# Token routing rearranged, and the pacing of the tail's gathers replaced, in a fused attention and mixture-of-experts kernel

**Profile.** How to read it: one execution, slowest core, us unless ns; L and a number is a source line. 1 busy time by engine, 2 the same in 40 slices (tenths; PEclk the granted TensorE clock), 3 DMA queues, 4 the chain that set the end, 5 groups by cost and what they waited for, 6 DMA issues and landing times.

```text
span 443.3 us, 11174 instructions
## 1 busy us (share of the span) xinstructions
PE 359.0 (81%) x3670; PEld 292.7 (66%) x3670; DVE 327.0 (74%) x811; ACT 246.4 (56%) x552; POOL 261.9 (59%) x287
## 2 busy tenths in 40 slices
PE   5926395599999999999999999992699979947346
PEld 3413163588889999999999999942366746635124
DVE  2899997699998776777777777602898948638841
ACT  3576385588986778666666667752364413413100
POOL 0087104766666665555556557048888888888840
PEclk9976555699999999999999999997699967986687
DMA  7999872359888665666556656384334333334321
GB/s 232 306 258 306 292 254 80 97 141 210 203 153 250 215 181 168 178 179 178 178 176 181 178 173 194 112 258 126 94 94 120 109 107 106 95 107 119 106 85 47
DMA packets 53738, 73.64 MB, mean 166 GB/s; under 512 B 17461, under 2 KB 42071, under 8 KB 53687
## 3 DMA queue, kind: packets, MB, share of 16 engines
q1 hardware_dynamic: 37984, 38.78, 29.0%
q0 software_dynamic: 10704, 31.32, 25.8%
q10 hardware_dynamic: 4999, 2.88, 2.4%
HBM read 49.75 MB, written 21.10 MB: 160 GB/s over the span
## 4 chain that ended last, share of the span: by engine, by line
PE 44%; DVE 20%; POOL 20%; issue 8%; ACT 3%; DMA 3%; ACTq 0%; POOLq 0%; DVEq 0%
PE ps L1050 16%; PE ps L1067 15%; POOL W L462 11%; DVE W L794 5%; PE ps L1026 5%; POOL GR L462 5%; POOL TR L462 3%; PE ps L1014 2%; DVE XR L699 2%; DVE TR L822 2%; PE ps L1149 2%; DMA W<-y_dram,row_of 1%; PE ps L1095 1%; PE ps L946 1%; DVE XR L771 1%
## 5 line engine op out<-in xcount | busy, mean ns | idle before, releaser
L451 POOL DMA_INDIRECT XR<-xs_dram,token_of x100 | 102.7, 1027 | 79.7 <-issue 40.5
L1050 PE MATMUL ps<-TR,W 128*88 128x128 f16 x1524 | 107.4, 220 | 0.6 <-DVE TR L813 0.6
L1067 PE MATMUL ps<-W,TR 88*128 x762 | 104.0, 272 | 3.2 <-DVE TR L822 3.0
L1050 PEld LDWEIGHTS ps<-TR,W 128*88 x1524 | 101.3, 121 | 2.3 <-DVE TR L813 0.9
L576 ACT ACTIVATE TR<-ps,b1s 88x128 f32<-88x128 f32 x254 | 78.6, 360 | 26.2 <-PE ps L1050 25.4
L462 POOL DMA_INDIRECT W<-y_dram,row_of x56 | 61.1, 1091 | 28.6 <-DMA y_dram<-XR 15.6
L1067 PEld LDWEIGHTS ps<-W,TR 88*128 88x128 f16 x762 | 68.9, 97 | 11.7 <-issue 2.8
L813 DVE COPY TR<-ps 128x512 f16<-128x512 f16 x127 | 53.2, 419 | 27.9 <-PE ps L1026 27.5
L586 ACT ACTIVATE XR<-ps,XR 128x256 f32<-128x256 f32 x100 | 47.4, 474 | 24.4 <-PE ps L1067 22.7
L822 DVE TENSOR_TENSOR TR<-TR 88x256 f16<-88x256 f32 x127 | 54.9, 432 | 4.3
L1026 PE MATMUL ps<-ch,XR 128*128 128x128 f16 x400 | 39.5, 222 | 10.2 <-DVE TR L813 5.3
(11 more groups left out here) (153 smaller groups left out, 560.3 us busy)
## 6 DMA issues: line engine op xcount, KB each, us to landing
y_dram<-XR SPq DMA_DIRECT2D x127, 128.0 KB
W<-in_w SPq DMA_DIRECT2D x30, 352.0 KB
XR<-in_x SPq DMA_DIRECT2D x4, 512.0 KB, 8.0
xs_dram<-SR ACTq DMA_DIRECT2D x1, 2048.0 KB, 29.9
W<-in_x SPq DMA_DIRECT2D x1, 2048.0 KB, 9.0
out<-W SPq DMA_DIRECT2D x16, 128.0 KB
XR<-xs_dram,token_of POOLq DMA_INDIRECT x100, 3.3
GR<-in_w SPq DMA_DIRECT2D x3, 352.0 KB, 18.5
```

The costliest lines, as they stand in the source:

```text
L451: eng.indirect_dma_start(out=xg[blk % XRING].bitcast(U16), out_offset=None, in_=xs_dram, in_offset=bass.IndirectOffsetOnAxis(ap=token_of[: ...
L1050: ins = eng.matmul(ps_h[blk % 3][:, m * P:(m + 1) * P], w1[m, k, part], xgT[:, r, x_part, :], start=(j == 0), stop=(j == 3 * KD - 1))
L1067: ins = eng.matmul(ps_y[blk % 3], h[:, r, m, :], w2[m, part], start=(j == 0), stop=(j == 5))
```

**Starting point.**

- time, median of 3 runs: 444.26 us (443.62 to 445.21)
- the profiled execution's own time: 445.08 us
- its span in the trace: 443.3 us
- mean granted TensorE clock: 0.877
- busy: TensorE, VectorE, GpSimd, ScalarE: 81%, 74%, 59%, 56%
- chain that ended last, by engine: TensorE 44%, VectorE 20%, GpSimd 20%, issue 8%
- start to the token lists (L788): 0 to 71.8 us
- blocks: to 290.7 us
- tail: from 290.7 to 443.3 us

**Task.**

```python
def attention(xn):                      # 16 heads of 16
    q, kv = (xn @ W_q.T).reshape(B, S, H, hd), (xn @ W_kv.T).reshape(B, S, H, hd)
    qf, kvf = l2_normalize(fft(q)), l2_normalize(fft(kv))
    return ifft(qf * cumsum(kvf, axis=1)).real.reshape(B, S, D) @ W_o.T

def experts(flat):                      # 32 routed experts, top 6, 2 shared; hidden 176
    probs = softmax(flat @ router_w + router_b)
    topk_p, topk_i = top_k(probs, 6); topk_p /= topk_p.sum(-1, keepdims=True)
    gates = zeros((T, 32)).at[arange(T)[:, None], topk_i].add(topk_p)
    shared = sum(relu(flat @ sw1[i] + sb1[i]) @ sw2[i] + sb2[i] for i in range(2)) / 2
    return shared + sum(gates[:, e:e+1] * (relu(flat @ rw1[e] + rb1[e]) @ rw2[e] + rb2[e]) for e in range(32))
```

**Change tried.** The first two weight steps are now split by TensorE and ScalarE (`unit_product`: the fp32 weights times the identity less a scaled identity times the high half, in PSUM), no longer by GpSimd. GpSimd's subtraction for the tokens waits until all of them are normalised. Two weight steps fewer are split by VectorE ahead of the pipeline, and two more beside it, at closer intervals. Five products of small weights stand behind the counts in place of three, and VectorE's part of them comes ahead of the token lists. SyncE holds back the loads of the weight steps from 9 on until the gates are in DRAM. In the tail the memsets are gone, and ahead of 21 gathers GpSimd waits for counts of TensorE.

```diff
-        POOL_STEPS, SOON = 2, 6
-        N_EARLY = 4
-        LOW_AT = {1 + 8 * n // 3: SOON + n for n in range(NW - SOON)}
+        PE_STEPS, SOON = 2, 4
+        UNITS = 2 * GS * PE_STEPS
+        N_EARLY = 2
+        FIRST_LOADS = 9
+        LOW_AT = {1 + 23 * n // 10: SOON + n for n in range(NW - SOON)}
         HIGH_AT = {max(0, blk - 2): step for blk, step in LOW_AT.items()}
...
-            if step < POOL_STEPS:
-                eng.wait_ge(s_wp, 2 * (step + 1))
+            if step < PE_STEPS:
+                eng.wait_ge(s_ul, 2 * GS * (step + 1))
             else:
-                eng.wait_ge(s_wd, 2 * (step + 1 - POOL_STEPS))
+                eng.wait_ge(s_wd, 2 * (step + 1 - PE_STEPS))
...
-            return ps[2 + c // 2 % 2][:, c % 2 * D:(c % 2 + 1) * D]
+            return ps[(6, 2, 3, 4)[c // 2]][:, c % 2 * D:(c % 2 + 1) * D]
+
+        def unit(u):
+
+            step, part = divmod(u, 2 * GS)
+            raw, hi, lo = split(step)[part // GS]
+            rows, words = (P, KD * HID) if part < GS else (HC, 2 * D)
+            return ps[2 + u % 2][0:rows, 0:words], raw[:, part % GS, :], hi[:, part % GS, :], lo[:, part % GS, :]
...
-                weights(0)
+                for step in range(PE_STEPS):
+                    weights(step)
                 for dst, name in zip((*w_raw, f_mat, g_mat), ("wq", "wkv", "woT", "f_mat", "g_mat")):
                     eng.dma_start(dst, a[name]).then_inc(s_raw, 16)
-                for step in range(1, NW - 1):
+                for step in range(PE_STEPS, FIRST_LOADS):
+                    weights(step)
+                eng.wait_ge(s_gd, 16)
+                for step in range(FIRST_LOADS, NW - 1):
                     weights(step)
                 eng.wait_ge(s_csum, 1)
                 eng.wait_ge(s_ab, N_SMALL)
...
-                eng.wait_ge(s_log, 1)
-                eng.memset(again, 1.0).then_inc(s_again, 1)
-                eng.wait_ge(s_again, 1)
-                eng.memset(again.rearrange("p (e t) -> p e t", e=E)[:, :, 0], 0.0).then_inc(s_again, 1)
-
+                eng.wait_ge(s_xn, NT)
                 for g in range(B):
                     t = slice(g * TB, (g + 1) * TB)
                     eng.wait_ge(s_xh, g + 1)
                     eng.tensor_tensor(xs[:, t, 1, :], xn[:, t, :], xs[:, t, 0, :], ALU.subtract).then_inc(s_xs, TB)
-                def low(step):
-                    eng.wait_ge(s_wh, high_done(step))
-                    for raw, w_hi, w_lo in split(step):
-                        eng.tensor_tensor(w_lo, raw, w_hi, ALU.subtract).then_inc(s_wp, 1)
+                    if g == 0:
+                        eng.wait_ge(s_log, 1)
+                        eng.memset(again, 1.0).then_inc(s_again, 1)
+                        eng.wait_ge(s_again, 1)
+                        eng.memset(again.rearrange("p (e t) -> p e t", e=E)[:, :, 0], 0.0).then_inc(s_again, 1)
 
                 eng.wait_ge(s_exp, 2)
                 eng.tensor_tensor(gates[:, :, :], prb[:, :, :], mask, ALU.mult).then_inc(s_prod, 1)
-                for step in range(POOL_STEPS):
-                    low(step)
                 eng.wait_ge(s_rcp, 1)
...
+                def attention_heard(n):
+
+                    if n == 6:
+                        eng.wait_ge(s_sp, 4)
+                        eng.wait_ge(s_sh, 2)
+                    elif n == 9:
+                        eng.wait_ge(s_nm, 1)
+                    elif n == 20:
+                        eng.wait_ge(s_ex, 2)
+                    elif n == 23:
+                        eng.wait_ge(s_sh, SH)
+                    elif n == 26:
...
+                    elif n == 57:
+                        eng.wait_ge(s_ex, 6)
+                    elif n == 60:
+                        eng.wait_ge(s_o, 7)
+                        eng.wait_ge(s_sh, 3 * SH)
+                    elif n == 63:
+                        eng.wait_ge(s_sp, 16)
+                    elif n == 66:
+                        eng.wait_ge(s_o, 8)
+                        eng.wait_ge(s_sh, 3 * SH + 2)
...
                 for t in range(NT):
                     r = t % ROWS
                     eng.wait_ge(s_sum, rows_added(t // ROWS - 1, r))
                     for k in range(TOPK):
+                        attention_heard(TOPK * t + k)
                         eng.indirect_dma_start(
                             out=rows[r][k], out_offset=None, in_=y_dram,
                             in_offset=bass.IndirectOffsetOnAxis(ap=row_of[:, t, k:k + 1], axis=0)).then_inc(s_r[r], 16)
-                        if k % 2 == 1:
-                            if t or k > 1:
-                                eng.wait_ge(s_pause, TOPK // 2 * t + k // 2)
-                            eng.memset(pause[:, :], 0.0).then_inc(s_pause, 1)
...
-                        if step < POOL_STEPS:
-                            eng.activation(raw, raw, ACT.Copy, scale=SC).then_inc(s_wh, 1)
+
+                def unit_high(u):
+                    if u % (2 * GS) == 0:
+                        eng.wait_ge(s_w[u // (2 * GS)], 32)
+                    _, raw, hi, _ = unit(u)
+                    eng.activation(hi, raw, ACT.Copy, scale=SC).then_inc(s_uh, 1)
+
+                def unit_low(u):
+                    psum, _, _, lo = unit(u)
+                    eng.wait_ge(s_up, u + 1)
+                    eng.activation(lo, psum, ACT.Copy, scale=SC).then_inc(s_ul, 1)
+
+                def units_split(some):
+                    for u in some:
+                        unit_high(u)
+                        if u >= 1:
+                            unit_low(u - 1)
...
                     eng.activation(xs[:, t, 0, :], xn[:, t, :], ACT.Copy).then_inc(s_xh, 1)
+                    if g == 0:
+                        eng.wait_ge(s_log, 1)
+                    if g < GS:
+                        units_split(range(2 * g, 2 * g + 2))
...
                 HALF = NT // 2
-                eng.wait_ge(s_log, 1)
-                high(0)
                 for c in range(N_EARLY):
                     small_high(c)
...
                               xs.rearrange("p t h d -> p t (h d)").bitcast(U16)).then_inc(s_xsd, 16)
-                high(1)
+                units_split(range(2 * GS, UNITS))
+                unit_low(UNITS - 1)
                 for c in range(N_EARLY, N_SMALL):
                     small_high(c)
-                high(2)
                 for t in range(NT):
                     tokens(t)
-                    if t == 6:
+                    if t == 2:
                         eng.wait_ge(s_gates, 1)
                         eng.activation(gates_s, gates[:, :, :], ACT.Copy, scale=1.0 / (SC * SC)).then_inc(s_gs, 1)
                         eng.wait_ge(s_gs, 1)
                         eng.dma_start(xs_dram[:, 2 * D:].rearrange("(t p) c -> p t c", p=P),
                                       gates_s.rearrange("p t e -> p (t e)").bitcast(U16).rearrange("p (t e) -> p t e", t=NT)
                                       ).then_inc(s_gd, 16)
-                for step in range(POOL_STEPS + 1, SOON):
+                for step in range(PE_STEPS, SOON):
                     high(step)
...
+                below = ps[1][:, :]
                 upto_et = upto.rearrange("p (e t) -> p e t", e=E)
                 eng.wait_ge(s_mask, 2)
-                own(eng.tensor_tensor_scan(upto, again, ps[7][:, :], 0.0, ALU.mult, ALU.add))
+                own(eng.tensor_tensor_scan(upto, again, upto, 0.0, ALU.mult, ALU.add))
...
-                own(eng.tensor_tensor(ps[6][:, :], pos, ps[6][:, :], ALU.add))
-                own(eng.scalar_tensor_tensor(rank, ps[6][:, :].rearrange("p (e t) -> p t e", e=E), 1.0, mask, ALU.add, ALU.mult))
+                eng.wait_ge(s_cnt, 2)
+                own(eng.tensor_tensor(below, pos, below, ALU.add))
+                own(eng.scalar_tensor_tensor(rank, below.rearrange("p (e t) -> p t e", e=E), 1.0, mask, ALU.add, ALU.mult))
...
                 eng.wait_ge(s_ebr, 1)
                 eng.tensor_copy(experts[:, :], ps[6][0:1, 0:TABLE]).then_inc(s_lists, 1)
+                for c in range(N_EARLY, N_SMALL):
+                    small_low(c)
                 eng.wait_ge(s_tab, NT * TOPK)
                 own(eng.tensor_scalar(unused, ps[7][:, 0:TABLE], 0.0, cf[:, C_TOKID:C_TOKID + 1], ALU.is_equal, ALU.mult))
                 eng.scalar_tensor_tensor(token_of[:, :], ps[7][:, 0:TABLE], -1.0, unused, ALU.add, ALU.add).then_inc(s_lists, 1)
...
-                for c in range(N_EARLY, N_SMALL):
-                    small_low(c)
-                for step in range(POOL_STEPS, SOON):
+                for step in range(PE_STEPS, SOON):
                     low(step)
                 eng.wait_ge(s_gd, 16)
                 pipeline([(2, tokens_out), (-1, units_hi), (-1, units_lo), (0, beside)])
...
                 def small_weights(c):
-                    if c >= N_EARLY and c % 2 == 0:
-                        eng.wait_ge(s_abl, c - 2)
+                    if c == N_EARLY:
```

(83 more changed lines are left out.)

**Outcome.** The edit saved 0.79% of the run time.

| | before | changed |
|---|---|---|
| median of all 42 runs each, us | 444.40 | 442.37 |
| lowest, us | 440.48 | 437.02 |
| middle half of the runs, us | 442.2 to 445.7 | 439.9 to 448.9 |
| profiled execution: time, span, us | 445.08, 443.3 | 444.69, 442.9 |

The ratio to the kernel before is 0.9921 (95% interval 0.9899 to 0.9944). It leaves out runs over 1.5% above the fastest of their kernel, here 20 of the changed kernel's 42 and 6 of the 42 before, and so is lower than the ratio of the medians, 0.9954. Measured once more beside the kernel before, 12 runs, the changed kernel came to 1.0000 (0.9960 to 1.0041). So the gain lies between nothing and 3.5 us; 434.5 us, with 428 to 441, was forecast.

A forecast was written before the change was run, and what follows sets the result against it. One chain from normalising to token lists was taken to bind ahead of the pipeline, GpSimd's gathers in the tail. 444.3 less 8.5 (lists) and 1 (small low halves) gave 434.8, so 434.5 us, range 428 to 441.

The forecast's parts named there:

- Normalising gives 5 us back, the small operations 3: Ahead of the token lists: normalising undisturbed by GpSimd's subtraction saves about 5 us; the 32-column operation and scan save 3.
- One-hots 9 us sooner, the lists' products 7, the lists 8.5: Ahead of the pipeline: one-hots start 9 us sooner, TensorE's work limits the lists' products to about 7, lists 8.5 sooner.
- A higher clock may give 1 to 2 us: At the lists' products, 10 us long: they keep their size, though a clock above 0.5 may give 1 to 2 us.
- Behind the lists VectorE has 5 us less to do: Between lists and first layer: three small low halves go (1 us), two of four weight-split steps move beside the pipeline (4 us).
- the unlikely way to a slower time: Seven held weight steps (4.9 MB) start around 50 us and crowd first gathers and stores, ending at 447 us; slower: 0.06.
- Two weight steps beside the pipeline give 4 us back: In the pipeline, where VectorE binds up to about 136 us: the two moved weight-split steps cost the 4 us again.
- The tail is even: In the tail's gathers on GpSimd: no gain expected, as gathers start 1.25 us apart with or without a memset.

**Why the prediction was wrong.**

Forecast were 434.5 us, 9.8 less than before; measured were 3.5 less by the ratio of the first 42 runs and none in a later 12. **The main cause: in the profile of the changed kernel the first layer started 6.0 us sooner and not the 13.5 that were forecast (8.5 from the token lists, 5 behind them), because the first gathers of tokens ran into weight loads that the same change holds back: from the lists to the first layer it took 12.4 us where 5.5 were forecast, and 7.9 with those loads out of the way.** A second cause is argued from comparing profiles: in five of seven other profiles with the new routing TensorE did its part of the weight splitting, where it stands late, at half its clock, and the lists stood 4 to 6 us later.

- *Normalising gives 5 us back, the small operations 3.* Right in mechanism. Normalising went from 9.72 to 5.25 us, and the two operations of 3.53 and 2.1 to 0.2 each, 5.2 in all. With only GpSimd's wait taken out, one tile again took 2.8 us beside GpSimd; with extra subtractions on GpSimd two operations of 0.2 us beside them took 1.20 and 1.28. The Trainium skill, "SBUF — State Buffer", section "SBUF: two separate sides", has a port pair that GpSimd and VectorE, in a two-port mode or with two inputs in SBUF, lock against each other for a whole instruction; the traces agree, with a 32-column operation that began at 34.81 us, just behind a subtraction, and ended with it at 36.09.
- *One-hots 9 us sooner, the lists' products 7, the lists 8.5.* Measured 7.6, 5.8 and 8.0 in the profile. Not foreseen was that VectorE would stand still for 3.2 us ahead of the scan, for a small product of TensorE. And it held for one course of the clock only: in the second profile of the changed kernel the one-hots started 9.4 us sooner, but the lists' products only 0.4 and the lists 2.7.
- *A higher clock may give 1 to 2 us.* Mis-sized, and in another place. The lists' products ran at half the clock again from 48 us on in the profile. It is the weight units and small products of TensorE ahead of them that the clock moves: these, which stand between the counts and the lists' products, are 8.4 us of TensorE's time at the full clock and 14.8 at half. At the full clock the lists stood at 63.6 to 63.8 us, at half at 68.1 to 69.5; before, 71.8. This term is about 5 us, and it differs between two profiles of one kernel.
- *Behind the lists VectorE has 5 us less to do.* **This is the step that failed.** The work did go, but the first layer now waits for gathers, and the last of them landed in 7.34 us where the median landing before was 3.3: sixteen weight loads (5.7 MB), issued from 52.6 us on, were landing until 84. From the lists to the first layer it became 12.4 us in place of 10.5, and not 5.5. The prediction named this collision, but as the unlikely way to a slower time, and left it out of the sum. With those loads moved behind the first blocks the gather landed in 2.8 us and the first layer stood 7.9 us behind the lists. So 4.5 of the missing 6.9 us are the loads; the other 2.4 were missing from the sum too, which had no term for issuing three gathers in turn and landing the last. That kernel took 456.1 us all the same, as the blocks' stores then stood behind the loads; with no load held back the gates' store took 25 us, the first layer came 4.5 us later than in the changed kernel, and the ratio to the kernel before was 0.9997.
- *Two weight steps beside the pipeline give 4 us back.* Less than that: from the first layer to the tail's first gather it took 211.1 us before and 213.4 after, 2.3 more.
- *The tail is even.* Right, as far as the times can tell. The old routing with the new tail had a ratio of 1.0011 (0.9973 to 1.0049); the changed kernel with the memsets back 0.9964 against 1.0000 with its own tail in the same rounds. A memset hides in the 0.30 us between two gathers, and in the profile of the changed kernel each gather starts 0.3 us behind the last.

Summed in the changed kernel's profile: lists 8.0 us sooner, 2.0 lost up to the first layer, 2.3 beside the pipeline, so 3.7 at the first tail gather. The rest of the way to that profile's span, 0.4 us shorter, is mostly 0.8 in the gathers and 2.3 in the last 42 matmuls, which took 9.38 us at a granted clock of 0.50 to 0.57, where they had taken 7.11 at 0.50 and then 0.90.

What stays open: what makes the clock take one course or the other in a given run, and what parts the changed kernel's times into 22 from 437.0 to 442.5 us and 20 from 444.8 us up (its middle half of runs spans 9.0 us, that of the kernel before 3.4). Its two profiles show both courses of the clock, and both are executions of the upper group (444.69 and 445.18 us): the one, with TensorE's late weight work at the full clock, had a gather of 4.42 us in the tail (1.01 us in six of the ten profiles), and its last 42 matmuls took 9.38 us; in the other, with that work at half the clock, that gather took 1.01 us and those matmuls 6.69. So the clock ahead of the lists doesn't part the groups by itself, and how the clock and the slow gather add up to the times is argued from ten profiles and not shown. Even the shorter runs, 439.9 us in their median, stay 5.4 us above the forecast.

**What to carry to other kernels.**

A gain upstream is worth what the next thing in line leaves of it: before summing, ask what will be on the DMA queues at the new, earlier time, above all if the change itself holds loads back. Work moved to TensorE to free another engine is at its dearest right ahead of a critical product, where it may run at half the clock. And where one kernel's runs spread by 2%, a difference of 0.8% between two kernels should be measured again in other rounds, beside the halves of the change, before it is explained.

**What was not expected of the hardware.**

- Operations on 32 columns (0.18 us alone) took 3.53 us beside GpSimd's weight split before, and 1.20 and 1.28 with extra subtractions beside them.
- A store issued behind sixteen weight loads of SyncE took 16.5 us to land. The Trainium skill, "DMA: Bandwidth & Descriptors", section "Queues, rings and completion order", says that each DMA engine takes the descriptors of one queue in order; by that rule a store behind these 5.7 MB waits for them, and the trace agrees, with its 16.5 us.
- The same kind of gather on GpSimd takes 0.95 us or, at place 59 of the 96, 4.42 in four profiles of ten and 1.01 in the six others; the slow ones end within 0.15 us of VectorE's next pause, but what holds them no run shows.
- TensorE's full clock was granted from 34 to 44 us in one run of a kernel and from 28 to 32 us in another, with half of it from 34 to 44; the lists were 5.3 us apart.
